# Two-sided feature transform with a small network: the opening loads spread over two DMA queues

## What was changed

The pieces of the opening come out of one array in device memory (`head`). The second block of the first tile and the whole second tile of samples are loaded on ScalarE's queue, after the 257th output's weights (`wp`), which are split off from the constants and loaded first there. The rest of the constants is loaded together with the sides at slot 16; before, the constants came after the sixth tile and the sides at slot 10. VectorE sets up the bf16 weights of the 257th output after the fifth tile instead of the seventh, and TensorE's first bf16 products come before the eighth tile instead of the ninth. The mixes of phase 0 come at slots 26 and 30 instead of 23 and 24. The general path, which does not run on these inputs, works slot by slot and stands behind three branches on TensorE in place of one.

```diff
@@ -59,11 +59,18 @@
                slice(2 * KC - KS, 2 * KC), slice(KC, 2 * KC - KS))
+HEAD_ROWS = ([("slab", HALF + COLS), ("block", COLS), ("w1", HALF), ("x1", WIDE), ("w2", KS * HALF), ("x2", WIDE),
+              ("x3", WIDE), ("w3", KS * HALF), ("x4", WIDE), ("w4", KS * HALF)]
+             + [(f"x{t}", WIDE) for t in range(KC + 1, FIRST * KS)])
+HEAD_WORDS = P * sum(words for _, words in HEAD_ROWS)
 ACT_CAST = {s for s in range(FIRST, SLOTS) if s % 2 == 1} | {24}
-PE_PAIRS = {4: (0, 2), 15: (12,)}
+PE_PAIRS = {3 * KS + 1: (0, 2), 15 * KS: (12,)}
 PE_PSQ = {s + h for firsts in PE_PAIRS.values() for s in firsts for h in range(2)}
@@ -72,12 +79,15 @@
 DVE_DRAIN = 18
-ACT_BLACK = (23, 24)
-DVE_MIX = (23, 24)
+ACT_BLACK = (26, 30)
+DVE_MIX = (26, 30)
 PSQ_FIRST = 38
 LAST_CHECKS = 37
 LOW_SUM = 38
 PE_FLAG = 36
+LATE_LOADS = 16
 C_FTB = 0
@@ -93,6 +103,15 @@
 C_ALL = C_WP + KT
+def head_part(head, name):
+    at = 0
+    for other, words in HEAD_ROWS:
+        if other == name:
+            return head[at:at + P * words].rearrange("(p n) -> p n", p=P)
+        at += P * words
 def casts_before(s, scalar):
     return sum((other in ACT_CAST) == scalar for other in range(FIRST, s))
...
@@ -406,16 +426,13 @@
                 sp.dma_start(x_raw[:, s % RING], x[s]).then_inc(x_landed[s % RING], 16)
             def load_first(t):
-                sp.dma_start(x_raw[:, t // KS, t % KS], x_first[t - 1]).then_inc(x_first_landed[t - 1], 16)
+                sp.dma_start(x_raw[:, t // KS, t % KS], head_part(head, f"x{t}")).then_inc(x_first_landed[t - 1], 16)
             def load_first_weights(part):
-                dram = w_one if part == 1 else w_pairs[part - 2]
-                sp.dma_start(first_raw(part), dram).then_inc(w_first_landed[part - 1], 16)
-            sp.dma_start(raw[:, W_END - HALF:W_END + COLS], slab).then_inc(slab_landed, 16)
-            sp.dma_start(x_raw[:, 0, 0, COLS:WIDE], x_block).then_inc(x_block_landed, 16)
+                sp.dma_start(first_raw(part), head_part(head, f"w{part}")).then_inc(w_first_landed[part - 1], 16)
+            sp.dma_start(raw[:, W_END - HALF:W_END + COLS], head_part(head, "slab")).then_inc(slab_landed, 16)
             load_first_weights(1)
-            load_first(1)
             load_first_weights(2)
             load_first(2)
             load_first(3)
@@ -423,7 +440,6 @@
             load_first(4)
             load_first_weights(4)
             load_first(5)
-            sp.dma_start(con[:, :], consts).then_inc(con_landed, 16)
             load_first(6)
             load_first(7)
             load_weights(2)
@@ -432,7 +448,8 @@
             for s in range(FIRST, SLOTS):
                 if FIRST < s < PER and s % CH_SLOTS == 0:
                     load_weights(s // CH_SLOTS)
-                if s == PER // 2:
+                if s == LATE_LOADS:
+                    sp.dma_start(con[:, 0:C_WP], consts).then_inc(con_landed, 16)
                     sp.dma_start(side[:, :], stm.partition_broadcast(P)).then_inc(side_landed, 16)
                 load_slot(s)
...
@@ -491,6 +507,9 @@
                 act.wait_ge(slab_landed if part == 0 else w_first_landed[part - 1], 16)
                 nc.scalar.copy(w_hi[:, FIRST_TILES[part]], first_raw(part)).then_inc(hi_first_ready, 1)
+            act.dma_start(con[:, C_WP:C_ALL], wp).then_inc(wp_landed, 16)
+            act.dma_start(x_raw[:, 0, 0, COLS:WIDE], head_part(head, "block")).then_inc(x_block_landed, 16)
+            act.dma_start(x_raw[:, 0, 1], head_part(head, "x1")).then_inc(x_first_landed[0], 16)
             for part in range(4):
                 first_hi_part(part)
             for s in range(1, SLOTS):
@@ -566,12 +585,12 @@
             def set_up_psq():
-                dve.wait_ge(con_landed, 16)
+                dve.wait_ge(wp_landed, 16)
                 dve.wait_ge(psq_w_zeroed, 1)
-                wp = con[:, C_WP:C_WP + KT]
-                nc.vector.tensor_copy(psq_w[:, :, 0], wp).then_inc(setup_step, 1)
+                weights = con[:, C_WP:C_WP + KT]
+                nc.vector.tensor_copy(psq_w[:, :, 0], weights).then_inc(setup_step, 1)
                 dve.wait_ge(setup_step, 1)
-                nc.vector.tensor_tensor(psq_rest[:, 0, :], wp, psq_w[:, :, 0], ALU.subtract).then_inc(setup_step, 1)
+                nc.vector.tensor_tensor(psq_rest[:, 0, :], weights, psq_w[:, :, 0], ALU.subtract).then_inc(setup_step, 1)
                 dve.wait_ge(setup_step, 2)
                 nc.vector.tensor_copy(psq_w[:, :, 1], psq_rest[:, 0, :]).then_inc(setup_step, 1)
                 dve.wait_ge(setup_step, 3)
@@ -579,8 +598,6 @@
                                         ALU.subtract).then_inc(setup_step, 1)
                 dve.wait_ge(setup_step, 4)
                 nc.vector.tensor_copy(psq_w[:, :, 2], psq_rest[:, 1, :]).then_inc(psq_w_ready, 1)
-                nc.vector.tensor_scalar(psq_bias[:, :], con[:, C_BP:C_BP + 1], 2.0, None,
-                                        ALU.mult).then_inc(psq_bias_ready, 1)
             def cast_first(t, cols):
                 s, kk = t // KS, t % KS
@@ -605,7 +622,7 @@
                     lo_part(2)
                 wait_tile(dve, t)
                 cast_first(t, slice(0, WIDE))
-                if t == 3 * KS:
+                if t == 2 * KS:
                     set_up_psq()
             wait_landed(dve, FIRST - 1)
             add_psq(FIRST - 1)
@@ -621,6 +638,9 @@
                 if s == PER:
                     dve.wait_ge(side_landed, 16)
                     dve.wait_ge(psq_added, KS * psq_before(s))
+                    dve.wait_ge(con_landed, 16)
+                    nc.vector.tensor_scalar(psq_bias[:, :], con[:, C_BP:C_BP + 1], 2.0, None,
+                                            ALU.mult).then_inc(psq_bias_ready, 1)
                     dve.wait_ge(psq_bias_ready, 1)
                     dve_psq_sum(dve, 0, 0)
                 if s == LOW_SUM:
...
@@ -762,10 +781,6 @@
                     last.then_inc(main_done, 1)
             for s in range(2, BODY):
-                if s in PE_PAIRS:
-                    pe.wait_ge(psq_w_ready, 1)
-                    for first in PE_PAIRS[s]:
-                        psq_products(first)
                 if s == PE_FLAG:
                     pe.wait_ge(low_sum_ready, 1)
                     nc.tensor.matmul(FLAG_AT, low_sum[:, :], ones[:, 0:1], start=True, stop=True,
@@ -785,6 +800,10 @@
                 if s >= FIRST:
                     wait_cast(pe, s)
                 for kk in range(KS):
+                    if KS * s + kk in PE_PAIRS:
+                        pe.wait_ge(psq_w_ready, 1)
+                        for first in PE_PAIRS[KS * s + kk]:
+                            psq_products(first)
                     if s < FIRST:
                         pe.wait_ge(cast_first_ready, FIRST_CASTS[KS * s + kk])
                     for m in range(MT):
@@ -806,7 +825,13 @@
                         pe.wait_ge(flag_ready, 1)
                         general = pe.value_load(flag[0:1, 0:1], min_val=0, max_val=1)
                         with pe.If(general == 1):
-                            pe_general(pe)
+                            pe_general_phase(pe, 0)
+                        with pe.If(general == 1):
+                            pe_general_layers(pe)
+                        with pe.If(general == 1):
+                            pe_general_phase(pe, 1)
+                            pe.wait_ge(hidden1_ready[2], 1)
+                            pe.wait_ge(g_cast_zeroed, SPREAD)
             pe.wait_ge(hidden0_ready[1], 1)
             pe_l2(pe, 0)
             pe_biases(pe)
@@ -841,15 +866,16 @@
     x = x.reshape(SLOTS, P, KS, WIDE)
     ft_w = np.asarray(L0_rec_ft_w)
     w = np.ascontiguousarray(feature_blocks(ft_w[0:HALF])[:, :, ::-1])
+    w_slots = np.ascontiguousarray(ft_w[0:HALF].reshape(HALF, PER, KS, P).transpose(1, 3, 2, 0))
     w_tiles = w.transpose(0, 2, 1, 3).reshape(KT, P, HALF)
     x_tiles = x[0:FIRST].transpose(0, 2, 1, 3).reshape(FIRST * KS, P, WIDE)
-    slab = np.concatenate([w_tiles[KC - 1], x_tiles[0][:, 0:COLS]], axis=1)
-    x_block = np.ascontiguousarray(x_tiles[0][:, COLS:WIDE])
-    x_first = np.ascontiguousarray(x_tiles[1:])
-    w_one = np.ascontiguousarray(w_tiles[KC - KS])
-    w_pairs = np.stack([np.concatenate([w_tiles[i] for i in range(tiles.start, tiles.stop)], axis=1)
-                        for tiles in FIRST_TILES[2:]])
-    consts = np.zeros((P, C_ALL), np.float32)
+    rows = {"slab": np.concatenate([w_tiles[KC - 1], x_tiles[0][:, 0:COLS]], axis=1), "block": x_tiles[0][:, COLS:WIDE]}
+    for t in range(1, FIRST * KS):
+        rows[f"x{t}"] = x_tiles[t]
+    for part in range(1, len(FIRST_TILES)):
+        rows[f"w{part}"] = np.concatenate(list(w_tiles[FIRST_TILES[part]]), axis=1)
+    head = np.concatenate([rows[name].reshape(-1) for name, _ in HEAD_ROWS])
+    consts = np.zeros((P, C_WP), np.float32)
     consts[:, C_FTB:C_FTB + MT] = np.asarray(L0_rec_ft_b)[0:HALF].reshape(MT, P).T
```

(45 more changed lines are left out.)

## The program it belongs to

```python
wp = wfts @ ft_w.T + ft_b            # ft_w: 257 x 5120
bp = bfts @ ft_w.T + ft_b
w, wpsqt = wp[:, :256], wp[:, 256:]
b, bpsqt = bp[:, :256], bp[:, 256:]
acc = stm * concat([w, b], 1) + (1.0 - stm) * concat([b, w], 1)
x = crelu(acc)                       # crelu(x) = clip(x, 0, 1)
x = crelu(x @ l1_w.T + l1_b)         # l1_w: 32 x 512
x = crelu(x @ l2_w.T + l2_b)         # l2_w: 32 x 32
x = x @ l3_w.T + l3_b
return x + (wpsqt + bpsqt) * (stm - 0.5)
```

## Where the time went without the edit

| | before |
|---|---|
| median of 3 runs | 165.62 us (165.45 to 166.11) |
| profiled execution | 165.72 us |
| span in its trace | 163.9 us |
| TensorE busy | 159.3 us, 97% of the span |
| VectorE busy | 141.5 us, 86% |
| ScalarE busy | 122.5 us, 75% |
| DMA | 48.12 MB, mean 294 GB/s |
| granted TensorE clock | 0.998 of full speed |

### Its profile

The page is one execution under the profiler, slowest core; times in us unless marked ns, Lnnn a source line. Parts: engine busy times, 40 slices in busy tenths (PEclk is TensorE's granted clock), DMA queues, the critical chain, the costliest instruction groups (busy, mean ns, idle before and its releaser), DMA issues.

```text
span 163.9 us, 2088 instructions
## 1 busy us (share of the span) xinstructions
PE 159.3 (97%) x785; PEld 125.7 (77%) x785; DVE 141.5 (86%) x161; ACT 122.5 (75%) x80; POOL 1.7 (1%) x9
## 2 busy tenths in 40 slices
PE   8899999899999999999999999999999999999993
PEld 2578768688888886888888888788888888788871
DVE  0464797899996599999999999999999999977782
ACT  3139399699989999999999999929997986401110
POOL 4000000000000000000000000000000000000000
PEclk9999999999999999999999999999999999999999
DMA  4999999999999996899999762999999900000000
GB/s 166 353 414 414 419 399 418 422 415 399 428 424 420 412 419 189 358 430 424 420 424 420 302 230 68 384 356 332 410 318 352 386 10 0 2 0 4 4 0 1
DMA packets 8667, 48.12 MB, mean 294 GB/s; under 512 B 968, under 2 KB 1232, under 8 KB 4176
## 3 DMA queue, kind: packets, MB, share of 16 engines
q1 hardware_dynamic: 8648, 47.97, 73.7%
q10 hardware_dynamic: 8, 0.00, 0.0%
HBM read 47.97 MB, written 0.00 MB: 293 GB/s over the span
## 4 chain that ended last, share of the span: by engine, by line
PE 88%; DMA 8%; DVE 1%; SPq 1%; issue 0%
PE bank L691 84%; DMA raw<-x 4%; DMA raw<-x_first 3%; PE bank L365 2%; DVE x_cast L545 1%; PE bank L705 1%; PE bank L374 0%; PE bank L349 0%; DVE x_cast L589 0%; SPq L413 0%; PE bank L356 0%; SPq L415 0%; SPq L416 0%; PE bank L381 0%; PE bank L385 0%
## 5 line engine op out<-in xcount | busy, mean ns | idle before, releaser
L691 PE MATMUL bank<-x_cast,w_hi 128*128 128x512 f32 x320 | 101.7, 394 | 1.3 <-DVE x_cast L589 0.7
L691 PE MATMUL bank<-x_cast,w_lo 128*128 128x512 f32 x320 | 100.7, 391 | 0.0
L557 DVE SCALAR_TENSOR_TENSOR psq_acc<-raw,con,psq_acc 128x1024 f32<-128x1024 f32 x64 | 78.2, 1285 | 0.2 <-DMA raw<-x 0.2
L481 ACT ACTIVATE low_bits<-raw 128x4096 uint8<-128x4096 uint16 x20 | 72.4, 3619 | 4.1 <-DMA raw<-x 4.0
L691 PEld LDWEIGHTS bank<-x_cast,w_hi 128*128 128x128 f32 x320 | 59.7, 189 | 16.8 <-issue 3.5
L691 PEld LDWEIGHTS bank<-x_cast,w_lo 128*128 128x128 f32 x320 | 60.3, 189 | 12.8
L488 ACT CAST x_cast<-raw 128x2048 fp32r<-128x2048 f32 x19 | 36.3, 1910 | 6.8 <-PE bank L691 3.7
L545 DVE CAST x_cast<-raw 128x2048 fp32r<-128x2048 f32 x16 | 19.6, 1227 | 1.1 <-DMA raw<-x 1.1
L589 DVE CAST x_cast<-raw 128x1024 fp32r<-128x1024 f32 (+1 forms) x12 | 7.1, 602 | 8.1 <-DMA raw<-x_first 4.2
L537 DVE TENSOR_TENSOR w_lo<-raw,w_hi 128x1024 fp32r<-128x1024 f32 x8 | 9.8, 1223 | 4.6 <-ACT w_hi L472 4.6
L272 ACT ACTIVATE black<-bank,con 128x256 f32<-128x256 f32 (+1 forms) x6 | 3.3, 545 | 12.6 <-PE bank L691 12.6
(11 more groups left out here) (51 smaller groups left out, 29.6 us busy)
## 6 DMA issues: line engine op xcount, KB each, us to landing
raw<-x SPq DMA_DIRECT2D x35, 1024.0 KB, 8.0
raw<-x_first SPq DMA_DIRECT2D x9, 512.0 KB, 8.5
raw<-w SPq DMA_DIRECT2D x8, 512.0 KB, 9.6
raw<-w_pairs SPq DMA_DIRECT2D x3, 256.0 KB, 7.3
side<-stm SPq DMA_DIRECT2D x1, 512.0 KB, 12.2
raw<-slab SPq DMA_DIRECT2D x1, 384.0 KB, 3.0
raw<-x_block SPq DMA_DIRECT2D x1, 256.0 KB, 3.5
con<-consts SPq DMA_DIRECT2D x1, 249.0 KB, 8.7
```

Source lines behind the costliest of these rows:

```text
L481: nc.scalar.activation(low_bits[:, :, :], words.rearrange("p k (n h) -> p k n h", h=2)[:, :, :, 0], ACT.Copy, accum_out=low_sums[:, pair:p ...
L557: done = nc.vector.scalar_tensor_tensor(acc, x_raw[:, s % RING, kk], weight, acc, ALU.mult, ALU.add)
L691: return nc.tensor.matmul(bank[:, acc_bank(s // PER, m, b), :], (w_hi, w_lo)[part][:, tile_place(k), m * P:(m + 1) * P], x_cast[:, s % CAS ...
```

## A guess before measuring

TensorE was taken as the bound, so only its waits could pay: 0.6 us for the later slot plus 0.1 us for the second tile made 0.7 us, 165.62 to 164.9 us, range 164.2 to 165.7.

## Timing with the edit

Change in run time: -0.44%.

| | before | after |
|---|---|---|
| median | 165.51 us (164.44 to 166.11, 8 runs) | 164.50 us (163.77 to 164.97, 8 runs) |
| profiled execution | 165.72 us | 164.96 us |
| span in its trace | 163.9 us | 163.2 us |
| ratio after to before | | 0.9956, 95% interval 0.9935 to 0.9977 |

On this chip the change makes the kernel 0.4% faster, about 0.7 us by the ratio (0.0044 of 165.5 us; the medians of the two columns differ by 1.0 us), clear of the measurement's uncertainty. These two ratios leave out the executions more than 1.5% above the fastest of the same kernel, six and four of twelve; the medians of all executions there, 167.3 and 166.0 us, hold them.

The account below looks back on a forecast made before the run.

Parts of the forecast that it names:

- Whole credit for the later slot's wait of 0.6 us: TensorE's wait for the cast of a later slot, whose load began at 22.22 us: credited whole, 0.6 us less.
- The reason given first: Later slot's load: its buffer is freed by the bf16 products, which run one tile earlier, about 1.8 us.
- A credit of 0.1 us for the second tile, asked for earlier on a second queue: Opening: second tile expected up to 0.7 us earlier, most of it lost again at the seventh tile; 0.1 us credited.
- The seventh tile as a limit: Seventh tile starts at 17.60 us, when VectorE has the weights' low part, which waited behind ScalarE's bit check; order unchanged.
- The way to the other side: Opening: first slab shares DMA engines, weights, check and seventh tile about a microsecond later: 166.5 us; slower given 0.08.
- The first link: Opening: the first slab now shares the DMA engines with the other queue, so the weights come later.
- Mixes, sides and branches counted as zero: Later mixes and loads act where TensorE does not wait; they and two more branches were counted as zero.

## Afterwards

### Why the prediction was right in its time and half wrong in its reasons

**The main cause.** The gain of about 0.7 us on the first chip comes from the part of the change that has nothing to do with a second queue for samples. With the second block and the second tile put back on SyncE's queue, the rest of the change alone measured 0.9954 (0.9925 to 0.9983) of before on one chip and 0.9975 (0.9947 to 1.0003), not clear of 1, on another; the whole change measured 0.9956 on the first. What this rest does in the traces is to end TensorE's wait of 0.6 us for a later slot, whose load into a used buffer had landed late: the products behind it start at 30.20 instead of 30.71 us. That the constants taken out of the opening and the earlier bf16 products do this, and not another piece of the rest, is read from the traces; no run takes them alone. The second queue as the change builds it took time away: on the fourth chip the whole change measured 1.0014 (0.9978 to 1.0050) and the rest alone 0.9954, the second tile was cast 0.75 us later than before on the first chip, and on two others, where it came at 9.2 and 9.6 us instead of 7.5 us, no gain was left (1.0014 and 1.003).

**Whole credit for the later slot's wait of 0.6 us.** The wait did go, and this carried the forecast of 164.9 us against 164.5 us. The reason given first, that an earlier bf16 product frees the buffer earlier, does not carry it alone: with that one edit the load was issued 2.1 us earlier, stayed in flight 8.45 us instead of 7.09 us, and the time was 165.16 against 165.23 us (0.9995, 0.9973 to 1.0017). The DMA engines moved 411 to 424 GB/s from 20 to 30 us in that run, so what comes ahead of a load counts as well as when it is issued. On the same chip the kernel that also had the constants out, with its samples on SyncE's queue, issued the load at almost the same time (19.95 against 20.08 us) and cast the slot 0.45 us earlier (28.10 against 28.55 us). A third kernel on that chip, the one before with only its second block and second tile moved to ScalarE's queue, issued the load at 22.86 us and cast the slot from 28.32 us, so the moment of issue alone decides little. The constants are 0.23 MB, about 0.6 us at 413 GB/s, an estimate from the windows, so they can account for this; one trace of each kernel is not a measurement of it. How the gain divides between the two was not separated, since the run with the constants back in the opening fell on a chip where the second tile came too late for it to show.

**A sum that came out right partly by luck.** The forecast was 0.6 us for the later slot and 0.1 us for the second tile. In the two first traces the late second tile left TensorE 0.46 us behind at the seventh tile; from there to the thirteenth it gained 0.97 us (12.14 against 13.11 us), of which the pause of 1.22 us between 29.49 and 30.71 us, where products otherwise start 0.46 us apart, makes 0.76 us; and another 0.25 us came in the long stretches behind, where nothing was forecast and one trace of each kernel can't tell it from chance. That is 0.76 us in all, near the 0.7 us forecast, though neither term had its size.

**A credit of 0.1 us for the second tile, asked for earlier on a second queue.** This step failed in sign. It took for granted that a load issued 0.47 us earlier on an emptier queue lands earlier. In the trace after the change TensorE's wait for the tile was 2.1 us instead of 0.7 us, and the seventh tile started at 18.06 us instead of 17.60 us. The cause is not a second queue by itself but what stands first on it: the weights of the 257th output, 128 pieces of 160 bytes. With these moved behind the second tile, that tile was cast from 6.6 us on both chips tried, and the kernel took 164.02 and 163.99 us, 0.9938 (0.9909 to 0.9968) and 0.9921 (0.9894 to 0.9949) of before; side by side on one chip the change as made took 165.99 us (1.0014). That edit also asks for the samples 0.47 us earlier, and no run separates the two; but the tile came at least 1.6 us earlier, more than three times as much. With only the second block and the second tile moved to ScalarE's queue in the kernel before, and nothing small there, the tile was cast from 6.59 us, 0.92 us earlier than before. Why pieces of 20 KB in all hold up the 512 KB behind them by 1.6 us and more is not shown. The traces show only that a small rest is late: after 7 us ScalarE's queue still moved 0.12 MB in the change as made, and nothing with the small pieces behind, on one chip.

**The seventh tile as a limit.** The forecast let the seventh tile start no earlier than about 17.6 us because ScalarE's bit check sits ahead of the weights it needs. Before the change those weights were ready at 16.85 us, and VectorE's cast of the tile itself, done at 17.46 us, came last. In the trace after the change the check kept its place (11.85 us against 11.91 us), so this limit held, but TensorE, late by the second tile, ran behind it. The limit is not fixed, though: with the small weights moved behind the second tile the check began at 11.00 us and the seventh tile at 16.70 us, against 11.66 and 17.36 us with the samples on SyncE's queue on the same chip. So a second queue with nothing small in front brought this tile forward by 0.7 us, where the forecast credited 0.1 us.

**The way to the other side.** It was to be a first slab delayed by the other queue, weights and check about a microsecond later, and 166.5 us. In the change as made the slab came 0.14 us later (cast from 3.95 us instead of 3.81 us) and the check did not move. The first link is real where the samples stand first on the second queue: the slab was then cast from 4.77 us, on a chip where it was 3.85 us with the samples on SyncE's queue. The second is not: on that chip the check then began at 11.00 us instead of 11.66 us, earlier and not later. The two queues together had moved more by then. From 4 to 6 us, on that chip, the samples on SyncE's queue and then the samples first on ScalarE's queue (the last number is GB/s):

```profile
4.00:6.00 2.00, 2.00 (x7) 1.31 (x6) 1.04 (x3) 0.54 (x2) 0.00 (x0) 1.00 0.98 260
```

```profile
4.00:6.00 2.00, 1.43 (x5) 0.59 (x4) 1.19 (x3) 0.70 (x2) 0.00 (x0) 1.00 1.05 394
```

The Trainium skill, page "DMA: Bandwidth & Descriptors", section "Issuing engines are not separate DMA queues", says that issuing from several engines saves only the time to issue. In this stretch the measurement differs, 394 against 260 GB/s; from 8 to 15 us the two kernels move 409 and 412 GB/s, in line with the page. A second queue is not enough for it: the change as made, with the small weights in front, moved 273 GB/s from 4 to 6 us on the same chip. Why is not shown. What did cost time was something the forecast had not named: on a third chip, in the changed kernel with the constants back in the opening, the granted clock fell to 0.50 from 11 to 14 us after a wait of 2.9 us for the second tile, 48 products took 12.79 us instead of 11.20 us, and the kernel took 167.4 us. The Trainium skill, page "TensorE: Matmul & The Clock Gate", section "What's actually happening", has the array at 1.2 GHz after it has been idle and at 2.4 GHz after it has been busy; this trace agrees, while a wait of 2.8 us on the fourth chip left the clock at 1.00.

**Mixes, sides and branches counted as zero.** They are worth next to nothing: TensorE's long stretch from slot 15 to slot 36 took 76.39 us against 76.52 us, and its last set 14.75 us in both.

### What to carry to other kernels

Before counting an earlier issue as an earlier landing, look at whether the DMA engines are full in that stretch: where they move 410 GB/s, 2.1 us of earlier issue gave 0.8 us, and bytes taken out from ahead of the load count too. Look at what stands ahead of a critical load on its queue, small pieces above all, and try them behind it: one moved line was worth 1.5 to 2 us on one chip, more than the rest of the change. When a forecast time comes true, check each term at a place in the trace between them: here 0.46 us lost ahead of the seventh tile hid behind 0.97 us won after it. Compare a change of the opening on more than one chip, since the same kernel measured 0.9956, 1.0014 and 1.003 of before.

### What the runs showed of the hardware

A load of 512 KB issued behind 128 pieces of 160 bytes and a block of 256 KB on the same queue landed at 8.2, 9.1, 9.2 and 9.6 us in four traces, and at 6.6 us in all three with nothing small in front, where it was issued up to 0.5 us earlier.

A wait of TensorE of nearly the same length does not always bring its clock down: with 2.76 us on the fourth chip the granted clock was 1.00 throughout, with 2.84 and 2.88 us on the third it fell to 0.50, the lower of its two levels, for about three microseconds. The long times go with this: in the nine sets of runs on the other three chips every execution of 166.7 us or more has a mean granted clock of 0.977 to 0.99, and every shorter one 0.996 or more.

The first products can run at about half pace although the rows give a granted clock of 1.00 for them. With the small weights behind the second tile, an execution of 165.03 us had these rows,

```profile
7.20 1.05 PE L711 MATMUL bank<-x_cast,w_hi 128*128 128x512 f32 x2
8.05 1.05 PE L711 MATMUL bank<-x_cast,w_lo 128*128 128x512 f32 x2
```

and the same kernel in an execution of 163.85 us these:

```profile
6.82 0.62 PE L711 MATMUL bank<-x_cast,w_lo 128*128 128x512 f32 x2
7.28 0.63 PE L711 MATMUL bank<-x_cast,w_hi 128*128 128x512 f32 x2
```

Two products start 0.85 us after the two ahead of them in the first and 0.46 us in the second, with the second tile cast at the same time (6.62 and 6.60 us). The two traces, of two chips, differ by 1.1 us in their spans, as do the two groups into which that kernel's executions fall (163.7 to 164.2 us and 165.0 to 165.5 us). That the pace at the start is what parts the groups is likely, but shown by one trace of each only.
